# Maxima of the next attention pass: dealt out by a step's TensorE work, and three of them inside a long projection

## The edit

The weights of the steps are computed once the jobs are in place: the fixed share plus a number for each job's kind. In steps of L0 and cross that have maxima and a long job (`LONG`), the last three maxima per such job are held back (`kept`); `work` makes one after each of the first three matmuls of the projection (`breathe`). The rest goes over the same four places as before (`early`). VectorE's list is cut as before.

```diff
+LONG = ("query0", "out", "k", "q", "fc1_early")
...
+    PE_TIME = {"value": 2, "xturn": 1, "query0": 3, "key": 2, "sums": 1, "oT": 1, "out": 3, "hT": 1, "k": 3, "q": 3, "fc1_early": 3}
+    plans = []
+
+    def share(slot):
+
+        return SHARE[slot.step[1]] + sum(PE_TIME.get(job.kind, 0) for job in slot.jobs())
+
     def lead(n):
 
         steps = PASSES[n].st.steps
-        maxima(PASSES[n], [(at[n - 2 + i // steps, i % steps], SHARE[i % steps]) for i in range(LEAD, LEAD + steps)])
+        plans.append((PASSES[n], [], [at[n - 2 + i // steps, i % steps] for i in range(LEAD, LEAD + steps)]))
...
-    maxima(PASSES[1], [(x, 3) for x in soon] + [(at[0, i], 5) for i in range(LEAD)])
+    plans.append((PASSES[1], [(x, 3) for x in soon], [at[0, i] for i in range(LEAD)]))
...
-    maxima(PASSES[17], [(x, 2) for x in soon] + [(at[16, i], 5) for i in range(LEAD)])
+    plans.append((PASSES[17], [(x, 2) for x in soon], [at[16, i] for i in range(LEAD)]))
...
+    for one, first, some in plans:
+        maxima(one, first + [(slot, share(slot)) for slot in some])
...
-                def work(job):
+                def work(job, between=()):
...
+                    def breathe():
+                        if between:
+                            make_maxima([between.pop(0)])
...
                         for t in range(HT):
                             for c in range(DC):
                                 mm = nc.tensor.matmul(b[:, t * D:(t + 1) * D], src[:, c, t * P:(t + 1) * P], wt[:, c, :],
                                                       start=c == 0, stop=c == DC - 1)
+                                if t + c < HT + DC - 2:
+                                    breathe()
...
+                def kept(slot):
+
+                    long = [job for job in slot.late() if job.kind in LONG]
+                    return 3 * len(long) if slot.step and slot.step[0].st is not SELF and slot.maxima else 0
+
+                def early(slot, i):
+
+                    n, some = 4, slot.maxima[:len(slot.maxima) - kept(slot)]
+                    if slot.max_late:
+                        return some if i == n - 1 else []
+                    return some[-(-len(some) * i // n):-(-len(some) * (i + 1) // n)]
...
-                            make_maxima(cut(slot, 2 * k))
+                            make_maxima(early(slot, 2 * k))
...
-                            make_maxima(cut(slot, 2 * k + 1))
+                            make_maxima(early(slot, 2 * k + 1))
...
+                    rest_of = slot.maxima[len(slot.maxima) - kept(slot):]
                     for job in slot.late():
-                        work(job)
+                        work(job, rest_of if job.kind in LONG else ())
+                    make_maxima(rest_of)
```

More of the change, by code:

```diff
@@ L1738, in work @@
                                                       start=c == 0, stop=c == DC - 1)
+                                if o + c < 2 * DC - 2:
+                                    breathe()
                     if job.kind == "v" or job.kind == "out":
@@ L1758, in work @@
                                                       start=c == 0, stop=c == DC - 1)
+                                if i + c < DC:
+                                    breathe()
                     if job.kind == "fc2":
```

## What the kernel has to compute

```python
def rmsnorm(x, w): return x * rsqrt(mean(x * x) + 1e-6) * w
def attend(q, k, v, mask=0):                      # per head
    return softmax(q @ k.T / 4 + mask) @ v
# L0: cross attention to the context
xn, c = rmsnorm(x, gq), rmsnorm(ctx, gkv)
x = xn + attend(xn @ wq.T, c @ wk.T, c @ wv.T) @ wo.T + bo
# L1: self attention, cross attention, MLP
h = layernorm(x, attn_ln)
x = x + attend(h @ q_w.T + q_b, h @ k_w.T, h @ v_w.T + v_b, mask) @ o_w.T + o_b
h = layernorm(x, cross_ln)
x = x + attend(h @ cq_w.T + cq_b, ctx @ ck_w.T, ctx @ cv_w.T + cv_b) @ co_w.T + co_b
h = layernorm(x, mlp_ln)
x = x + gelu(h @ fc1_w.T + fc1_b) @ fc2_w.T + fc2_b
```

## The kernel as it stood

| | |
|---|---|
| measured runs | 576.88 us median of 3 (575.52 to 621.49) |
| the profiled execution | 567.24 us; span 565.4 us on its slowest core (cores 553.1 to 565.4) |
| TensorE busy | 497.5 us (88%), granted clock 0.936 of full on that core |
| VectorE busy | 392.2 us (69%) |
| ScalarE busy | 369.2 us (65%) |
| reduces of the maxima (L1178) | 257.8 us busy, 512 of them |
| score matmuls for the maxima (L1635) | 77.2 + 74.5 us busy |

### Profiler output for the unedited kernel

One profiled execution on the slowest core, in us unless ns is written; L12 is line 12 of the kernel. 1 busy time (PEld: TensorE's weight loads), 2 busy tenths in 40 slices (PEclk: granted clock), 3 DMA queues, 4 the chain that ended last, 5 costly groups with the idle time before them and its releaser, 6 DMA issues. The chain is left out here.

```text
span 565.4 us, 11422 instructions; the slowest of 8 cores (553.1 to 565.4 us)
## 1 busy us (share of the span) xinstructions
PE 497.5 (88%) x4133; PEld 231.3 (41%) x4133; DVE 392.2 (69%) x959; ACT 369.2 (65%) x651; POOL 108.6 (19%) x126
## 2 busy tenths in 40 slices
PE   3688999999999978997889788898989999988898
PEld 2553333343333433572344343333333333334376
DVE  3546788989999822338999838798658979981120
ACT  2641188978889777440878473287567979977822
POOL 5200030100780000051555442201000000010010
PEclk9998699999999999996999799899578979999999
DMA  7056743108100013244132010091010000000000
GB/s 209 14 143 118 100 140 86 31 1 223 46 3 1 1 30 90 68 112 103 44 63 46 2 49 0 9 197 37 1 46 4 2 1 1 2 2 1 1 20 19
DMA packets 30162, 29.23 MB, mean 52 GB/s; under 512 B 5252, under 2 KB 26741, under 8 KB 30101
## 3 DMA queue, kind: packets, MB, share of 16 engines
q1 hardware_dynamic: 28861, 27.73, 20.9%
q10 hardware_dynamic: 1248, 0.79, 0.6%
HBM read 21.71 MB, written 6.42 MB: 50 GB/s over the span
## 5 line engine op out<-in xcount | busy, mean ns | idle before, releaser
L1178 DVE TENSOR_REDUCE part_max<-psum 128x1 f32<-128x401 f32 (+1 forms) x512 | 257.8, 564 | 37.3 <-PE psum L1635 36.6
L1393 ACT ACTIVATE probs<-psum,score_scale 128x512 f32<-128x512 f32 (+1 forms) x416 | 252.9, 691 | 47.0 <-PE psum L1585 45.2
L1667 PE MATMUL psum<-probs,values_ctx 128*17 128x256 f32 (+1 forms) x1664 | 136.8, 402 | 5.5 <-ACT o_sum L1427 3.1
L1635 PE MATMUL psum<-keys_cross,queries 48*128 48x401 f16 (+1 forms) x265 | 77.2, 364 | 6.9 <-DVE part_max L1178 4.2
L1635 PE MATMUL psum<-keys_l,queries 48*128 48x401 f16 (+1 forms) x256 | 74.5, 350 | 6.0 <-DVE part_max L1178 2.4
L1585 PE MATMUL psum<-queries,keys_cross 50*128 50x256 f16 (+1 forms) x416 | 55.1, 291 | 2.4 <-ACT probs L1393 1.2
L1585 PE MATMUL psum<-queries,keys_l 50*128 50x256 f16 (+1 forms) x416 | 50.2, 273 | 3.6 <-ACT probs L1393 2.3
L1002 POOL TENSOR_TENSOR t_rstd<-t_spread,neg_half 128x2 f32<-128x2 f32 x6 | 4.2, 708 | 240.5 <-DVE t_spread L1289 240.5
L1667 PEld LDWEIGHTS psum<-probs,values_ctx 128*17 128x17 f32 (+1 forms) x1664 | 28.4, 96 | 53.7 <-issue 46.1
L1635 PEld LDWEIGHTS psum<-keys_cross,queries 48*128 48x128 f16 x265 | 22.6, 97 | 66.4 <-DVE part_max L1178 38.2
L976 POOL TENSOR_TENSOR probs<-probs,masks 128x512 f32<-128x512 f32 x32 | 40.7, 1273 | 44.4 <-ACT probs L1399 44.4
(11 more groups left out here) (153 smaller groups left out, 540.3 us busy)
## 6 DMA issues: line engine op xcount, KB each, us to landing
keys_cross<-k_parts_cross SPq DMA_DIRECT2D x12, 200.1 KB, 4.8
masks<-in_L_xattn_fc_w SPq DMA_DIRECT2D x2, 1024.0 KB, 13.5
keys_cross<-in_ctx_T SPq DMA_DIRECT2D x2, 800.5 KB, 7.4
probs<-in_ctx SPq DMA_DIRECT2D x3, 512.0 KB, 9.4
queries<-q_parts_self SPq DMA_DIRECT2D x24, 64.0 KB, 2.3
k_parts_L<-mask_parts SPq DMA_DIRECT2D x6, 200.5 KB, 4.3
k_parts_cross<-keys_self SPq DMA_DIRECT2D x6, 200.5 KB, 2.9
keys_l<-k_parts_L SPq DMA_DIRECT2D x6, 200.1 KB, 7.1
```

The costliest lines, as they stand in the source:

```text
L1178: op = nc.vector.tensor_reduce(dst, bank(use)[:, 0:cw], AX.X, ALU.max)
L1393: nc.scalar.activation(weights_of(c), bank(use)[0:r], ACT.Exp, scale=score_scale[0:r, SC[one.st]:SC[one.st] + 1]).then_inc(use.read[0], 1)
L1635: mm = nc.tensor.matmul(bank(use)[:, 0:cw], queries_h[e * PW:e * PW + KP, unit.slot, b, qt * P:(qt + 1) * P], keys(st)[e * PW:e * PW + KP, ...
L1667: last = nc.tensor.matmul(o_ps[32 * j:32 * j + VH, part * HQ:(part + 1) * HQ], values(st)[0:r, unit.g, t, one.head(j), :], probs[0:r, of.n ...
```

## Timing with the edit

Run time went up by 0.76%.

The changed kernel took 575.24 us, the median of 21 runs (568.43 to 615.76), the kernel before on the same chips 570.15 us (21 runs, 565.49 to 621.49). The ratio is 1.0076, with a 95% interval of 1.0042 to 1.0111: slower by about 4.3 us. In some executions the cores of one die, or of both, run at a lower clock and take longer; the ratio leaves these out, the medians do not.

A forecast was written before the change was run, and what follows sets the result against it. TensorE and VectorE were taken to limit L0 and cross in turns; three places at 1.3 us less a little, 3 to 3.5 us, plus some tenths from weights, gave 573.5 us, from 567.5 to 578.5 eight times in ten.

The forecast's parts named there:

- The longer projection, with three more matmuls inside, delays the scores behind it, which takes some back: At the projections holding maxima: later scores take back part of the gain, sized only as "a little".
- In each, three reduces (1.7 us) can now run where VectorE stood idle, which is worth at most that idle, 1.3 us by the row shown: At five long jobs in L0 and cross: three reduces fill VectorE's idle, gaining at most 1.3 us each.
- The 1.3 us: Gain claimed at each of three projections, from VectorE's idle of 1.26 us around the L0 output projection.
- some tenths from weights that spare steps with transposes: In the dealing of maxima to steps: weights spare steps with transposes, a gain of some tenths of a us.
- there TensorE binds and nothing is won: At two of the five long jobs, in or next to the 0.50 clock stretch: TensorE busy all 10 us, no gain.
- The rival named, a longer stretch at the lower clock: Denser TensorE stream gets clock 0.50 for another ten microseconds: costs about 4 us, 581 us; slower by over 2%: 0.03.
- the time stayed within 2% of the kernel before: Whole kernel: a time within 2% of the kernel before, given a chance of 0.93.
- the change removes no work: Each pass: the same 32 reduces of 565 ns, only dealt out by weights.
- five projections hold maxima: In L0 and cross: only five long jobs share a step with maxima.

## Review

### Why the prediction was wrong

The forecast was 573.5 us against 576.88, a gain of 3 to 3.5 us; it came out 4.3 us slower by the ratio. The kernel walks the keys in steps; each step also makes its share of a later pass's row maxima, a TensorE score matmul of 128 x 401 and a VectorE reduce of it, and some steps end with a projection of eight float32 matmuls. The change gave such a step seven maxima in place of five and put three of them between the matmuls of the projection. "At equal clock" below is a core's span read at a mean granted clock of 0.945; a stretch is a part of the kernel on a core at clock 1.00.

- **Main cause: three breaks in each of the five projections.** Putting single maxima between the float32 matmuls, three of them, turned a projection of 1.93 us into one of 3.33 us, 0.47 us for each maximum. With the same three maxima made in a row at one break it was 2.57 us, 0.21 us each, and the kernel stood 3.3 us lower at equal clock (561.1 against 564.3 us), all but 0.5 us of the loss. The parts of 0.47 can be read off: two float32 matmuls followed by a matmul of another kind hold TensorE 0.63 us, while inside an unbroken projection two take 0.43 ((1.93 less 0.63) / 3), so a break costs 0.20 us; and the maximum, alone between two of them, takes 0.27 us where one of three in a row takes about 0.15. The Trainium skill, "TensorE: Matmul & The Clock Gate", section "Step-by-step: what each phase is for", says that a matmul in a stream hides its drain behind the next one's fill and that loads of weights are pulled ahead where they do not conflict. The trace agrees as far as an unbroken stream is the cheaper one (0.43 against 0.63 us for two matmuls); whether either overlap is lost at a break no run here separates.
- **The step that failed: "The longer projection, with three more matmuls inside, delays the scores behind it, which takes some back", put at "a little".** That term was the largest. The scores came 1.40 us later, and ScalarE waited 3.29 us for them instead of 1.95. It was never priced, though the trace of the kernel before had a number for it: the matmul of a maximum has its 0.34 us on the timeline, and three of them are 1 us, nearly the gain claimed for a place.
- **"In each, three reduces (1.7 us) can now run where VectorE stood idle, which is worth at most that idle, 1.3 us by the row shown": the idle was not filled.** Maxima that arrive singly every 0.90 us feed a reduce of 0.57 us, so VectorE idled 0.33 us before each, 0.99 us in all. Over two passes with one projection VectorE's idle was 3.83 us before and 3.82 after. Its busy time rose from 33.27 to 33.99 us for the same reduces: three in a row take 1.54 us, alone each takes 0.57 to 0.58. That the two passes grew by as much, 0.71 us, does not make this rise the cause: with one break VectorE was still busy 33.69 us, and the passes took 0.53 us less.
- **The 1.3 us was the wrong price even where the idle is filled.** With one break the reduces did run in a row inside the projection. Against the kernel with the new shares alone this gained 0.18 and 0.23 us in the two stretches of two passes and 1.1 us for the kernel at equal clock (561.1 against 562.1, with standard errors of 0.3 and 0.2), not 3.5. Moving a maximum away is worth only what the place it leaves gives back, and in no place read here was that a reduce of 0.565 us. In the pass before the one with L0's projection, where the reduces stand in one row, a maximum fewer was worth 0.47 us. In a quiet step of the next pass it was worth 0.21 us; from the scores of that step to the next, 2.32 us in the kernel before and 2.11 in the changed one:

```profile
177.95 0.39 PE L1585 MATMUL psum<-queries,keys_l 50*128 50x256 f16 x4
...
180.27 0.45 PE L1585 MATMUL psum<-queries,keys_l 50*65 50x256 f16 x3
```

```profile
179.76 0.39 PE L1595 MATMUL psum<-queries,keys_l 50*128 50x256 f16 x4
...
181.87 0.29 PE L1595 MATMUL psum<-queries,keys_l 50*65 50x256 f16 x1
```

- **The "some tenths from weights that spare steps with transposes" had the wrong sign.** The weights do not spare such steps, they give them more. With the new shares alone and every projection whole the kernel was 1.6 us above the kernel before at equal clock. In L0 the two maxima that the long step got more made it 0.97 us longer (5.36 against 4.39 us from its scores to the next), as all seven reduces, 3.46 us, stood ahead of the projection and VectorE still idled 1.26 us in it; the places that the two came from gave back 0.47 and 0.21 us.
- **The terms as measured, at equal clock:** 560.6 us before, 1.6 more by the new shares, 1.1 less by three maxima in a row inside each projection, 3.3 more by splitting them over three breaks: 564.3 us. With the three maxima put behind the whole projection, no break at all, two passes of cross took 38.1 us, against 37.2 with one break and 37.8 with three: there VectorE idled 1.62 us and TensorE then waited for its banks. So the fewest breaks are not the best either. The total of that kernel, 1.7 us above the kernel before in 4 runs, is smaller than its stretches suggest, and this is left open.
- **"there TensorE binds and nothing is won" was said of two of the five projections, in or next to a stretch where the granted clock was 0.50:** at one of them, the output projection of self attention, a core of either kernel had clock 1.00, and the pass with it grew from 21.62 to 22.18 us (core 4 before, core 0 of the changed kernel). So it lost there as well.

```profile
380.52:402.14 21.62, 19.52 (x205) 8.01 (x205) 18.70 (x45) 16.94 (x29) 1.98 (x2) 1.00 0.02 6
```

```profile
382.67:404.85 22.18, 21.05 (x205) 8.12 (x204) 19.14 (x45) 17.06 (x29) 1.97 (x2) 1.00 0.01 3
```

- **The rival named, a longer stretch at the lower clock, did not decide it.** The mean granted clock of the eight cores is 0.944 in both profiles, 3.8 of the 4.3 us stay at equal clock, and 2.1 us of extra time stand in three stretches with a clock of 1.00.
- What held: the time stayed within 2% of the kernel before, the change removes no work, and five projections hold maxima.

### What to carry to other kernels

Work that is slipped into a run of matmuls to feed another engine should go in as one group, at one break: three single matmuls cost 0.47 us each, the same three in a row 0.21. It should go inside the run and not behind it: behind it, the fed engine idled 1.62 us and the two passes took 38.1 us in place of 37.2. Before pricing idle as a gain, price what the places that the work leaves give back (0.47 us a maximum where VectorE's reduces stand in a row, 0.21 in a quiet step), what the filler takes from the engine that carries it and who waits behind it; here ScalarE's scores stood behind the projection. And where granted clocks differ, compare spans at equal clock or stretches at full clock: the stretches used here repeated within 0.05 us from core to core, while the median of the same kernel moved by 15 us between chips.

### What the runs showed of the hardware

- A break of a float32 matmul stream cost 0.20 us of TensorE's time with no other engine to wait for: in the changed kernel the load of the maximum's weights behind the pair of float32 matmuls comes after 0.33 us of idle that the profile puts down to issue, to no other engine.

```profile
192.78 0.09 PEld L1645 LDWEIGHTS psum<-keys_l,queries 48*128 48x128 f16 x1 [0.33 <-issue]
```

- A VectorE reduce of 128 x 401 from PSUM takes 0.57 us when it starts from idle, but three in a row take 1.54 us: spreading them out makes VectorE busier for the same work.
- A core's span followed its mean granted clock closely, 4.3 us for each 0.01 at a clock of 0.93 or more and 4.9 us between 0.87 and 0.92, the size of the whole effect under study.
